# Scores and weighing of per-token attention on 64x64 tiles, one mask and split per half tile, two transpose banks

### What does this kernel compute?

```python
def layernorm(x): return (x - mean(x)) / sqrt(var(x) + 1e-5)

def attn(x, W_qkv, b_qkv):            # 16 heads of 32, for every token by itself
    q, k, v = split(x @ W_qkv + b_qkv)
    k = softmax(k, axis=-1)
    attn = einsum('bnhd,bngd->bnhg', q * 32 ** -0.5, k)   # 16 x 16 for each token
    return einsum('bnhg,bngd->bnhd', attn, v)

def ffn(x, w_up, w_down):
    h = gelu(ternary_linear(x, w_up))
    return ternary_linear(h, w_down)   # weights -1, 0, 1; rows divided by their rms

out = x + attn(layernorm(x)) + ffn(layernorm(x))   # x: 8192 tokens x 512, w_up: 2048 x 512
```

### What does the change do?

Two score matmuls, each of 64 columns of weights and 64 streamed columns, stand where one of 128 by 128 stood; each yields the products of four tokens and writes one half of the partitions. The masked scores of eight tokens are thus 128x64 and not 128x128, and a half tile (64 tokens) fills one bank: `scores`, `mask`, the high part, the remainder and `weigh` run once for each half tile, and not once for each quarter. Weighing takes two 64x64 matmuls where one of 128x128 weights stood. The scores now have one PSUM bank and the transposes two, one for k and one for q (for x: even and odd tiles). The tile's pieces now stand in one slot of TensorE's list, in the order scores, turns, weighing, and the lists of the other engines follow. The mask `same_token` is made on VectorE from the identity instead of `blocks` by GpSimd. Left out below: the bank index in `turn_x`, `x_out` and `qk_out`, the semaphore counts, the mask's making, and GpSimd's list, which follows ScalarE's.

```diff
@@ -153,12 +154,12 @@
-        tp = psum("tp", [P, 2 * GT], F16)
-        sc = [psum(f"sc{n}", [P, 4, P], F32) for n in range(2)]
+        tp = [psum(f"tp{n}", [P, 2 * GT], F16) for n in range(2)]
+        sc = psum("sc", [P, OCT // 2, 2 * D], F32)
         ov = psum("ov", [P, OCT // 2, 2, D], F32)
...
@@ -351,37 +352,40 @@

                 n = 2 * i + j
                 pe.wait_ge((klo_ready, qlo_ready)[j], 4 * s + i + 1)
-                if n >= 1:
-                    pe.wait_ge(rows_out, 8 * s + n)
+                if n >= 2:
+                    pe.wait_ge(rows_out, 8 * s + n - 1)
                 for m in range(PAIRED):
                     src = (K16, Q16)[j][:, m].rearrange("p a n -> p (a n)")
-                    last = pe.transpose(tp[:, m * P:(m + 1) * P], src, (order, q_order)[j][:])
+                    last = pe.transpose(tp[j][:, m * P:(m + 1) * P], src, (order, q_order)[j][:])
                 last.then_inc(qk_turned, 1)

-            def scores(s, i, j):
-
-                n = 4 * i + j
-                if j == 0:
+            def scores(s, i, h):
+                if h == 0:
                     pe.wait_ge(kT_in[i % 2], 128 * s + 64 * (i // 2) + 64)
                     pe.wait_ge(qT_in[i % 2], 192 * s + 96 * (i // 2) + 96)
-                wait_if_any(pe, af_ready, 16 * s + max(n - 1, 0))
-
-                k_oct = KT[:, i % 2].rearrange("p (i c l) -> p i l c", i=2, l=8)[:, j // 2]
+                wait_if_any(pe, af_ready, 8 * s + 2 * i + h)
+
+                k_oct = KT[:, i % 2].rearrange("p (i c l) -> p i l c", i=2, l=8)
                 q_oct = QT[:, i % 2].rearrange("p (a n q c) -> p n q a c", a=2, n=OCT, q=4)
-                for m in range(4):
-                    last = pe.matmul(sc[j % 2][:, m], k_oct[:, 4 * (j % 2) + m], q_oct[:, 4 * j + m], start=True, stop=True)
+                for n in range(OCT // 2):
+                    for z in range(2):
+                        own = slice(2 * D * z, 2 * D * (z + 1))
+                        last = pe.matmul(sc[own, n], k_oct[:, h, n, own], q_oct[:, 8 * h + n, 2 * z:2 * z + 2],
+                                         start=True, stop=True)
                 last.then_inc(sc_done, 1)

-            def weigh(s, i, j):
-                pe.wait_ge(alo_ready, 16 * s + 4 * i + j + 1)
-                if j == 0:
+            def weigh(s, i, h):
+                pe.wait_ge(consts_made, 7)
+                pe.wait_ge(alo_ready, 8 * s + 2 * i + h + 1)
+                if h == 0:
                     pe.wait_ge(vlo_ready, 4 * s + i + 1)
-                if j % 2 == 0:
-                    wait_if_any(pe, ov_out, 8 * s + 2 * i + j // 2)
-                for n in range(4 * j, 4 * j + 4):
+                wait_if_any(pe, ov_out, 8 * s + 2 * i + h)
+                for n in range(8 * h, 8 * h + 8):
                     for k, a in enumerate((a_hi, a_lo)):
-                        last = pe.matmul(ov[:, n % 8], a[:, n], V16[:, i, :, n * D:(n + 1) * D],
-                                         start=(k == 0), stop=(k == 1))
+                        for z in range(2):
+                            own = slice(2 * D * z, 2 * D * (z + 1))
+                            last = pe.matmul(ov[own, n % 8], a[own, n], V16[own, i, :, n * D:(n + 1) * D],
+                                             start=(k == 0), stop=(k == 1))
                 last.then_inc(av_done, 1)

@@ -413,55 +417,49 @@
             def group(s, more, begun=False):

                 for n in range(4):
-                    def attend(turned=None, weighed=None, scored=None):
-
-                        if weighed is not None and n >= 3:
-                            weigh(s, n - 3, weighed)
-                        if scored is not None and n >= 2:
-                            scores(s, n - 2, scored)
-                        if turned is not None and n >= 1:
-                            turn_qk(s, n - 1, turned)
                     if begun and n == 1:
                         pe.wait_ge(wt_out, 32)
                     if n or not begun:
                         project(s, n, 0, 1)
-                    attend(turned=0, weighed=0)
+                    if n >= 2:
+                        scores(s, n - 2, 0)
+                    if n >= 1:
+                        turn_qk(s, n - 1, 0)
                     if n or not begun:
                         up(s, 4 * n)
-                    attend(weighed=1, scored=0)
+                    if n >= 2:
+                        scores(s, n - 2, 1)
                     if n or not begun:
                         project(s, n, 1, 0)
-                    attend(turned=1, weighed=2, scored=1)
+                    if n >= 1:
+                        turn_qk(s, n - 1, 1)
                     if n or not begun:
                         up(s, 4 * n + 1)
-                    attend(weighed=3)
                     project(s, n, 2, 2)
-                    attend(scored=2)
+                    if n >= 2:
+                        weigh(s, n - 2, 0)
                     up(s, 4 * n + 2)
-                    attend(scored=3)
+                    if n >= 2:
+                        weigh(s, n - 2, 1)
                     up(s, 4 * n + 3)

                 fill = {
-                    0: {0: [(turn_qk, 3, 0), (weigh, 1, 0)], 1: [(weigh, 1, 1)],
-                        2: [(scores, 2, 0), (turn_qk, 3, 1)],
-                        4: [(weigh, 1, 2), (scores, 2, 1)], 5: [(weigh, 1, 3)],
-                        6: [(scores, 2, 2)], 7: [(scores, 2, 3)]},
-                    1: {1: [(weigh, 2, 0)], 2: [(scores, 3, 0)], 3: [(weigh, 2, 1)], 4: [(scores, 3, 1)],
-                        5: [(weigh, 2, 2), (scores, 3, 2)], 6: [(weigh, 2, 3)]},
-                    2: {0: [(scores, 3, 3)], 3: [(weigh, 3, 0)], 4: [(weigh, 3, 1)], 6: [(weigh, 3, 2)], 7: [(weigh, 3, 3)]},
+                    0: {0: [(scores, 2, 0), (turn_qk, 3, 0)], 2: [(turn_qk, 3, 1), (scores, 2, 1)], 5: [(weigh, 2, 0)], 7: [(weigh, 2, 1)]},
+                    1: {3: [(scores, 3, 0)], 6: [(scores, 3, 1)]},
+                    2: {1: [(weigh, 3, 0)], 4: [(weigh, 3, 1)]},
                     3: {}}
-                turned = {(2, 1): 0, (2, 6): 1, (3, 2): 2, (3, 5): 3}
+                turned = {(2, 2): 0, (2, 6): 1, (3, 2): 2, (3, 5): 3}
...
@@ -654,13 +657,12 @@
                 dve.transpose(vr.rearrange("p (n a b) -> p n a b", n=OCT, b=2),
                               v1.rearrange("p (g n u) -> p n g u", g=HEADS, u=2)).then_inc(v2_ready, 1)

-            def mask(s, i, j):
-
-                n = 4 * i + j
-                dve.wait_ge(sc_done, 16 * s + n + 1)
-                wait_if_any(dve, alo_ready, 16 * s + max(n - 1, 0))
-                dve.tensor_tensor(af[:, j % 2].rearrange("p (m n) -> p m n", m=4), sc[j % 2][:],
-                                  blocks[:].unsqueeze(1).broadcast_to([P, 4, P]),
+            def mask(s, i, h):
+
+                dve.wait_ge(sc_done, 8 * s + 2 * i + h + 1)
+                wait_if_any(dve, alo_ready, 8 * s + max(2 * i + h - 1, 0))
+                dve.tensor_tensor(af[:, h].rearrange("p (n c) -> p n c", n=OCT // 2), sc[:],
+                                  same_token[:].unsqueeze(1).broadcast_to([P, OCT // 2, 2 * D]),
                                   ALU.mult).then_inc(af_ready, 1)

...
@@ -714,21 +716,18 @@

             def group(s, more):
                 for n in range(4):
-                    def mask_quarter(j):
-                        if n >= 2:
-                            mask(s, n - 2, j)
                     k_first(s, n)
-                    mask_quarter(0)
+                    if n >= 2:
+                        mask(s, n - 2, 0)
                     k_sum(s, n)
-                    mask_quarter(1)
+                    if n >= 2:
+                        mask(s, n - 2, 1)
                     q_first(s, n)
                     h_parts(s, 2 * n)
-                    mask_quarter(2)
                     h_squares(s, 2 * n)
-                    v_first(s, n)
-                    mask_quarter(3)
                     if n == 3:
                         out_turn(s, 0)
+                    v_first(s, n)
                     h_parts(s, 2 * n + 1)
                     h_squares(s, 2 * n + 1)

@@ -737,37 +736,27 @@
                 mask(s, 2, 1)
                 if more:
                     ln_stats(s + 1, 0)
+                    ln_stats(s + 1, 1)
+                    ln_var(s + 1)
+                out_turn(s, 1)
                 sum_squares(s)
-                mask(s, 2, 2)
-                if more:
-                    ln_stats(s + 1, 1)
-                mask(s, 2, 3)
-                out_turn(s, 1)
-                if more:
-                    ln_var(s + 1)
-
-                mask(s, 3, 0)
+                add_x(s, 1)
                 h_gains(s)
                 final(s, 0)
-                mask(s, 3, 1)
                 if more:
                     ln_scale(s + 1)
                     proj_gains(s + 1)
                     normalise(s + 1, 0)
```

(168 more changed lines are left out.)

13 lines of the change are left out of this document (6 added, 7 removed).

### What does the profiler show before the change?

How to read it: one execution, slowest core, us unless ns; L and a number is a source line. 1 busy time by engine, 2 the same in 40 slices (tenths; PEclk the granted TensorE clock), 3 DMA queues, 4 the chain that set the end, 5 groups by cost and what they waited for, 6 DMA issues and landing times.

```text
span 1768.0 us, 32787 instructions
## 1 busy us (share of the span) xinstructions
PE 1640.9 (93%) x11328; PEld 868.1 (49%) x11328; DVE 1218.3 (69%) x1890; ACT 1205.5 (68%) x1648; POOL 963.1 (54%) x870
## 2 busy tenths in 40 slices
PE   1999989999899998989999899998999999899998
PEld 0645544545445454454455445454454455545454
DVE  6777685766757667685766757667685766857666
ACT  4884866848576584866848677584866848577583
POOL 2156573654736456473655737456373654737455
PEclk9999999999999999999999999999999999999999
DMA  7031221213122031221213222031221212223021
GB/s 303 13 84 49 72 60 43 75 37 83 53 65 59 25 94 47 71 53 42 73 45 79 53 67 62 24 95 42 77 53 37 76 47 72 59 61 70 24 67 54
DMA packets 178944, 113.45 MB, mean 64 GB/s; under 512 B 142944, under 2 KB 142944, under 8 KB 178400
## 3 DMA queue, kind: packets, MB, share of 16 engines
q1 hardware_dynamic: 178912, 113.04, 23.2%
HBM read 29.10 MB, written 16.78 MB: 26 GB/s over the span
## 4 chain that ended last, share of the span: by engine, by line
issue 25%; POOL 23%; PE 20%; DVE 16%; ACT 15%; POOLq 0%; DMA 0%; DVEq 0%; ACTq 0%
POOL region L1106 9%; PE ud L400 9%; PE proj L329 5%; ACT region L894 5%; ACT region L881 4%; PE ud L346 3%; POOL region L1101 3%; POOL region L1117 3%; DVE region L620 3%; DVE region L678 3%; ACT L881 2%; DVE region L671 2%; DVE region L662 2%; DVE region L652 2%; POOL region L1095 1%
## 5 line engine op out<-in xcount | busy, mean ns | idle before, releaser
L329 PE MATMUL proj<-wq,xT 128*128 128x512 f16 x2304 | 531.1, 380 | 20.0 <-issue 20.0
L400 PE MATMUL ud<-wdT,region 128*128 128x512 f16 x2048 | 505.9, 383 | 17.8 <-ACT region L881 17.8
L346 PE MATMUL ud<-xT,wuT 128*128 128x512 f16 x2048 | 478.6, 379 | 1.0 <-ACT region L881 1.0
L671 DVE SCALAR_TENSOR_TENSOR region<-region 128x1024 f16<-128x1024 f32 x128 | 173.0, 1352 | 308.7 <-ACT region L894 308.7
L1106 POOL TENSOR_TENSOR region<-region 128x512 f16<-128x512 f32 x256 | 314.7, 1234 | 95.0 <-ACT region L926 94.3
L329 PEld LDWEIGHTS proj<-wq,xT 128*128 128x128 f16 x2304 | 223.5, 98 | 281.7 <-issue 23.0
L346 PEld LDWEIGHTS ud<-xT,wuT 128*128 128x128 f16 x2048 | 193.7, 98 | 205.1 <-ACT region L881 2.5
L400 PEld LDWEIGHTS ud<-wdT,region 128*128 128x128 f16 x2048 | 184.5, 99 | 188.5 <-ACT region L881 25.7
L1117 POOL TENSOR_TENSOR region<-region 128x512 f32<-128x512 f32 x112 | 142.7, 1274 | 228.8 <-DVE region L678 228.8
L926 ACT CAST region<-region 128x512 f16<-128x512 f32 x256 | 158.5, 620 | 150.0 <-DVE region L662 149.0
L1086 POOL TENSOR_TENSOR region<-region,kinv 128x512 f32<-128x512 f32 x64 | 67.1, 1049 | 257.4 <-DVE kinv L641 257.4
(11 more groups left out here) (132 smaller groups left out, 2138.4 us busy)
## 6 DMA issues: line engine op xcount, KB each, us to landing
region<-region SPq DMA_DIRECT2D x384, 128.0 KB, 2.8
x_next<-in_L_attn_x_dram SPq DMA_DIRECT2D x16, 1024.0 KB, 5.1
region<-region SPq DMA_DIRECT2D x256, 64.0 KB, 2.0
out_dram<-region SPq DMA_DIRECT2D x64, 256.0 KB, 2.0
region<-in_L_ffn_w_up_dram SPq DMA_DIRECT2D x4, 1024.0 KB, 15.5
region<-in_L_ffn_w_down_dram SPq DMA_DIRECT2D x4, 1024.0 KB, 14.8
region<-in_L_attn_W_qkv_dram SPq DMA_DIRECT2D x4, 768.0 KB, 8.6
bias<-in_L_attn_b_qkv_dram SPq DMA_DIRECT2D x1, 768.0 KB, 12.1
```

Source lines behind the costliest of these rows:

```text
L329: last = pe.matmul(proj[n % 2][:], xT[:, part, c, i * P:(i + 1) * P], wq16[:, wpart, c, col * C:(col + 1) * C], start=(k == 0), stop=(k == ...
L346: last = pe.matmul(ud[f % 2][:], wuT[:, c, f * P:(f + 1) * P], xT[:, part, c, :], start=(c == 0 and part == 0), stop=(c == CC - 1 and part ...
L400: last = pe.matmul(ud[i % 2][:], hT[:, part, f, i * P:(i + 1) * P], wdT[:, f, :], start=(f == 0 and part == 0), stop=(f == FC - 1 and part ...
L671: dve.scalar_tensor_tensor(out=dst[1], in0=hp, scalar=H_SCALE, in1=dst[0], op0=ALU.mult, op1=ALU.subtract).then_inc(hlo_ready, 1)
```

### How fast was the old version?

| | |
|---|---|
| time, median of 3 (lowest to highest) | 1768.46 us (1767.97 to 1768.56) |
| the profiled execution: its own time, its span | 1769.7 us, 1768.0 us |
| TensorE busy | 1640.9 us, 93% |
| VectorE, ScalarE, GpSimd busy | 1218.3, 1205.5, 963.1 us |
| mask on VectorE, 256 of 128x512 | 172.4 us, 678 ns each |
| high part on ScalarE, 256 | 158.5 us, 620 ns each |
| remainder on GpSimd, 256 | 314.7 us, 1234 ns each |
| projections, down, up: 6400 matmuls of 128x512 | 531.1, 505.9, 478.6 us |
| scores, weighing: 1024 and 2048 matmuls | 107.5, 102.3 us |
| granted clock of TensorE | 0.995 of full speed |

### Faster or slower?

Change in run time: +3.6%.

The changed kernel takes 1831.74 us (median of 4, 1831.25 to 1832.47) against 1768.51 us for the kernel before in the same runs: a ratio of 1.0357, 95% interval 1.0339 to 1.0375, 63 us slower.

The account below looks back on a forecast made before the run. The prediction took TensorE to bound the kernel, busy for 1640.9 of 1768.0 us. It added 20 us for the small matmuls and tiling changes and took off 35 us of waits: 1768 + 20 - 35 = 1753 us, range 1712 to 1805.

Parts of the forecast that it names:

- At the 29 ns of a matmul with 64 streamed columns the scores cost the same as before, and with tiles side by side they save 30 us: TensorE's score matmuls, 32 a tile for 16: no change in cost one after another, 1.9 us a group saved in pairs.
- Weighing costs between nothing and 59 us more: TensorE's weighing matmuls, 64 a tile for 32: same cost if pairs run side by side, otherwise 3.7 us a group more.
- A little is lost where the tiling changes: On TensorE at changes of tiling: a small unsized loss, counted within the plus 20 us for scores and weighing.
- 35 of 67 us stay: TensorE's waits: 36.0 us transpose bank, 16.0 weighing bank, about 15 for the next group's x; 35 counted as saved.
- The strongest way to end slower: On TensorE: small tiles in sequence plus drains, 59 us or more against 35 saved, about 1795 us; chance of slower 0.38.
- 16 blocks of 0.24 and 0.23 us: TensorE's score and weighing matmuls before the change, in a group of four token tiles: 7.6 us a group.

### Why was the prediction wrong?

It forecast 1753 us (1712 to 1805), faster; 1831.7 us were measured, 3.6% slower than before. The main cause is the price of a score matmul. Its weights, the turned k, are read at every eighth f16 element, and such a matmul holds TensorE for about 60 ns whatever its width: 60 ns with 128 columns of weights and 128 streamed, 60 with 128 and 64, 67 with 64 and 64, in a 128x64 tile and in a 64x64 tile alike. The change doubled their number and so doubled the bill. With the weights at consecutive addresses, all else as changed, a block of 16 fell from 1.08 to 0.38 us and the kernel from 1831.7 to 1787.0 us.

- **At the 29 ns of a matmul with 64 streamed columns the scores cost the same as before, and with tiles side by side they save 30 us.** This step failed: they cost 0.69 us a block more, 88 us in all. The prediction priced them at the 29 ns of a weighing matmul, which streams 64 columns too, but loads weights that lie side by side. The page of before had the warning: it lists a weight load of the scores at 148 ns and one of weighing at 98 ns, for the same 128x128. In the time itself it hardly showed: 128 streamed columns over other weights took 56 ns in the transposes, and a score matmul 60. At 64 streamed columns weighing falls to 29 ns, but with full-width weights at every eighth element 16 score matmuls still took 60 ns each, so halving the streamed columns could save next to nothing.
- **Weighing costs between nothing and 59 us more.** It cost about 32 us: 0.62 us a block against 0.46, and 0.09 us for each entry into the tiling. The two tiles of a pair do overlap by estimate: twelve matmuls of 512 columns take 2.59 us, which is 27 ns for 64 columns, and a pair took 39 ns where two one after the other would take 54. That is not enough to make up for the doubled count. With weighing alone put back on full weights, the kernel took 1797.1 us.
- **A little is lost where the tiling changes.** 0.09 us for each of 256 blocks, 23 us (part of the 88 and the 32 above).
- **The second transpose bank removes 36 us of waits, the one score bank gives most of it back, and 35 of 67 us stay.** The mechanism was right and the place only half. In the changed kernel 61 us of listed waits went, more than predicted. One reason is a wait of 17.8 us for ScalarE in the down product, which the prediction did not count and which the new order removed; the other is that the score bank cost only 24.1 us there, as a TensorE that is slower in the blocks meets its masks later. With TensorE's work of before and all the rest changed, the score bank cost 61.8 us of waits and the kernel took 1756.9 us: the banks, the masks and the order gained 12 us, and part of that is a granted clock that fell in fewer groups. The prediction looked for the wait in the third tile of a group, whose scores stand in the down product; most of it stands in the first two tiles, where the mask comes behind the next tile's k on VectorE (1.60 and 1.09 us a group against 0.96).
- **Not seen at all:** more matmuls make a longer loop. At the start of thirteen groups TensorE waits 1 us and more, 15 us in all, and the queue for instructions moves 140 packets instead of 19. With 16 weighing matmuls a half tile instead of 32, both were gone, though the kernel gained only about 3 us beyond the 32 of weighing, mostly because the waits for the banks grew. The Trainium skill, Runtime: NRT & Kernel Launch, section Instruction fetch mechanics, says that a taken branch whose target is no longer held stops an engine until it is fetched; the runs agree.
- **The strongest way to end slower, tiles one after the other and a drain at each change of tiling, at about 1795 us.** It had the direction and the drain in it, but priced weighing at 59 us, where 32 were measured, and the scores at nothing, where they cost 88.

The prediction adds its 16 blocks of 0.24 and 0.23 us up to 7.6 us a group; they make 7.5, which changes nothing.

What the price of each part comes to: 88 us for the scores, 32 for weighing, 15 for the start of the groups, less 61 of other waits, is 75 us against 63 measured. Most of the 12 between them can be placed by estimate: about 6 us because the clock fell in five groups of the kernel before and in one of the changed kernel, about 5 because each listed wait is some 0.15 us shorter than the delay, and there are fewer waits.

Why a load at every eighth element takes so long is not settled by these runs. The Trainium skill, SBUF — State Buffer, section Door 1: The DMA port swizzle, says that SBUF is read in lines of 16 bytes and that an access which moves to a new line pays; eight f16 elements are 16 bytes, so here each element lies in a line of its own, and the fall from 213 to 112 ns a load agrees. That 64 columns take as long as 128 would fit the Trainium skill, TensorE: Matmul & The Clock Gate, section Weight-path perf modes — Fast Weight Load (FWL) and DoubleRow, by which the fast weight load wants 128 columns. The loads at consecutive addresses point the same way, 98 ns with 128 columns in weighing before and 109 with 64 after, but no run here shows it apart. Other distances than eight elements were not tried, nor k streamed and q loaded.

### What carries over to other kernels?

Before splitting matmuls into more and smaller ones, price a small one from rows with the same operand addresses, not from one of the same shape: the mean of its weight load is in the profile. Where a load at strided addresses sets the pace, as here, half as many columns save nothing and twice as many matmuls cost double. And ask whether the time taken off other engines sits in a wait of the bounding engine: here 326 us of work were taken off three engines, and with TensorE's work unchanged the kernel gained 12.

### What did the runs show of the hardware?

- A matmul with weights at every eighth f16 element took 60 ns at 128 columns of weights and 67 ns at 64; with consecutive weights a 128x64 one took 24 ns.
- Two 64x64 tiles on the diagonal, each with its own weight load, took 39 ns a pair with 64 streamed columns; a full matmul with as many took 29.
- Going from the full array to small tiles cost 0.09 us, the same for 128x64 and 64x64. What going back costs was not measured apart; it is inside the time of a block.
- A TensorE loop with 884 matmuls a turn was fetched anew each turn (140 instruction packets, 1 to 1.4 us of waiting at its start); loops of 756 (128 fewer, weighing on full weights) and of 692 were not (20 and 19 packets).
- In the kernel before, the granted clock fell to 0.50 (1.2 GHz) for some 3 us in five groups, each time after TensorE had waited 2.3 to 2.5 us; in other groups it waited 2.34 us as well and kept the clock. A fall cost about 1.6 us.
